# Expert weights requested one expert earlier, and each weight matrix split and awaited on its own

### What does this kernel compute?

```python
# L0: H = 256, weights of the two chosen experts are 1
_, idx = jax.lax.top_k(xf @ Wg + bg, 2)
mf = jax.nn.one_hot(idx, 8).sum(axis=-2)
h = gelu(jnp.einsum('td,edh->teh', xf, W1) + b1[None], approximate=False)
y = jnp.einsum('teh,ehd->ted', h, W2) + b2[None]
out = jnp.einsum('ted,te->td', y, mf)
# L2: H = 512, weights are the softmax of the two best scores
for e in range(8):
    h = relu(jnp.einsum('bsd,hd->bsh', x, W1[e]) + b1[e])
    y = jnp.einsum('bsh,dh->bsd', h, W2[e]) + b2[e]
    out = out + combine[..., e:e + 1] * y
```

### Which lines change?

Four things move. SyncE asks for the weights of expert e before the mixing row of e, and waits for them only on the split of expert e-2, so they follow the mixing row of e-1. GpSimd begins W1's split when the last up matmul of expert e-2 is done and W2's when its last down matmul is done. The first up matmul of an expert waits for W1's split alone, and the first down matmul has a new wait for W2's split. GpSimd counts `seen` once for a matrix and not once for an expert.

```diff
@@ moe_tensor: up, down
                 if (c, k) == (0, 0):
-                    pe.wait_ge(S("w_lo"), jj * 4 + (2 * (E * m + s + 1) + (4 if extra else 0)))
+                    pe.wait_ge(S("w_lo"), jj * 4 + (2 * (E * m + s) + 1 + (4 if extra else 0)))
                 pe.wait_ge(S("act_h"), at + 1)
...
             def down(jj, item):
                 i, s, c, k = item
+                if (c, k) == (0, 0):
+                    pe.wait_ge(S("w_lo"), jj * 4 + 2 * (E * m + s + 1))
                 pe.wait_ge(S("h_lo"), jj * per + (base + i + 1 + RING))
@@ moe_pool
-            def split(jj, s):
+            def split(jj, s, up=None, down=None):
                 pool.wait_ge(S(f"expert_w{s}"), jj * 32 + 32 + 32 * 4 * m)
-                pool.sem_inc(S("seen"), 1)
-                for w, raw in enumerate((w1_e[:, s, 0:H], w2_e[:, s, :, :].rearrange("p k d -> p (k d)")[:, 0:H])):
+                for w, (raw, name, used) in enumerate(
+                        ((w1_e[:, s, 0:H], "up", up),
+                         (w2_e[:, s, :, :].rearrange("p k d -> p (k d)")[:, 0:H], "down", down))):
+                    if used is not None:
+                        pool.wait_ge(S(name), used)
+                    pool.sem_inc(S("seen"), 1)
                     pool.tensor_copy(w_parts[:, s, w, 0, 0:H], raw).then_inc(S("w_hi"), 1)
                     pool.wait_ge(S("w_hi"), jj * 4 + (2 * (E * m + s) + w + 1))
                     pool.tensor_tensor(w_parts[:, s, w, 1, 0:H], raw, w_parts[:, s, w, 0, 0:H], ALU.subtract)\
...
             with pool.Fori(1, E // 2) as jj:
                 for s in range(2):
-
-                    pool.wait_ge(S("down"), (jj * 2 + s) * ITEMS[L] + (base - ITEMS[L] + RING))
-                    split(jj, s)
+                    split(jj, s, up=(jj * 2 + s) * ITEMS[L] + (base - ITEMS[L]),
+                          down=(jj * 2 + s) * ITEMS[L] + (base - ITEMS[L] + RING))
@@ moe_sync
                     e = jj * 2 + s
 
+                    sp.wait_ge(S("w_lo"), e * 2 + 2 * (E * m - 1))
+                    weights(e, s)
                     sp.wait_ge(S("prod"), e * ITEMS[L] + (base - ITEMS[L]))
                     mix(e, s)
-                    sp.wait_ge(S("w_lo"), e * 2 + 2 * (E * m - 1))
-                    weights(e, s)
```

### What does the profiler show before the change?

How to read it: one execution, slowest core, us unless ns; L and a number is a source line. 1 busy time by engine, 2 the same in 40 slices (tenths; PEclk the granted TensorE clock), 3 DMA queues, 4 the chain that set the end, 5 groups by cost and what they waited for, 6 DMA issues and landing times.

```text
span 1055.9 us, 15985 instructions
## 1 busy us (share of the span) xinstructions
PE 894.3 (85%) x4997; PEld 711.7 (67%) x4997; DVE 789.2 (75%) x1629; ACT 607.0 (57%) x1127; POOL 192.8 (18%) x175
## 2 busy tenths in 40 slices
PE   5997989969977788857968999999889999766568
PEld 4996777769943445434547777777589999622447
DVE  4896998758966786664357999999748899589541
ACT  5795788777654443332034888888686878234120
POOL 2001133100023445401020211121000000056400
PEclk9998999989996887667977999999979999789768
DMA  9910332000000000010001111220000000300001
GB/s 198 212 29 1 116 129 99 1 1 2 2 0 1 1 0 0 1 40 1 0 0 46 61 60 60 100 80 12 1 1 2 2 2 2 136 21 0 1 0 40
DMA packets 29399, 38.37 MB, mean 36 GB/s; under 512 B 4672, under 2 KB 25808, under 8 KB 27280
## 3 DMA queue, kind: packets, MB, share of 16 engines
q1 hardware_dynamic: 21024, 29.28, 8.4%
q0 software_dynamic: 8320, 8.39, 4.8%
HBM read 44.87 MB, written 1.18 MB: 44 GB/s over the span
## 4 chain that ended last, share of the span: by engine, by line
PE 66%; DVE 19%; issue 6%; ACT 4%; DMA 3%; POOL 2%; DVEq 0%; SPq 0%; ACTq 0%; POOLq 0%
PE ps L447 22%; PE ps L703 18%; PE ps L1371 4%; DVE h_parts L865 3%; DVE big L875 2%; DMA adjT<-in_adjT 2%; PE ps L1059 2%; DVE big L1251 2%; PE ps L1571 2%; PE ps L309 1%; DVE stats L269 1%; PE ps L422 1%; PE ps L990 1%; PE ps L385 1%; PE ps L670 1%
## 5 line engine op out<-in xcount | busy, mean ns | idle before, releaser
L447 PE MATMUL ps<-G,big 128*128 128x129 f32 x2048 | 239.9, 279 | 5.9 <-DVE big L572 5.8
L447 PEld LDWEIGHTS ps<-G,big 128*128 128x128 f32 x2048 | 236.4, 195 | 7.1 <-DVE big L572 5.2
L572 DVE SCALAR_TENSOR_TENSOR big<-big,F,adjT 128x512 f32<-128x512 f32 x256 | 184.9, 748 | 35.2 <-PE ps L447 13.8
L703 PE MATMUL ps<-hT_parts,w_parts 128*128 128x512 f32 x576 | 165.8, 399 | 8.1 <-POOL w_parts L897 5.6
L508 ACT ACTIVATE big<-ps,KF 128x512 f32<-128x512 f32 x256 | 159.5, 698 | 22.3 <-DVE big L572 18.7
L703 PE MATMUL ps<-h_parts,w_parts 128*128 128x512 f32 x576 | 163.9, 394 | 6.2 <-DVE h_parts L865 6.2
L865 DVE TENSOR_TENSOR h_parts<-big,h_parts 128x512 fp32r<-128x512 f32 x192 | 150.0, 782 | 1.1
L875 DVE TENSOR_TENSOR big<-big 128x512 f32<-128x512 f32 x192 | 138.0, 722 | 13.3 <-ACT big L790 10.7
L790 ACT ACTIVATE big<-ps,b_T 128x512 f32<-128x512 f32 x192 | 131.2, 687 | 19.1 <-PE ps L703 17.6
L783 ACT CAST h_parts<-big 128x512 fp32r<-128x512 f32 x192 | 118.3, 616 | 34.3 <-DVE big L875 34.0
L703 PEld LDWEIGHTS ps<-hT_parts,w_parts 128*128 128x128 f32 x576 | 110.2, 193 | 35.4 <-issue 6.6
(11 more groups left out here) (296 smaller groups left out, 1209.4 us busy)
## 6 DMA issues: line engine op xcount, KB each, us to landing
big<-comb_L SPq DMA_DIRECT2D x14, 1024.0 KB, 4.8
adjT<-in_adjT POOLq DMA_DIRECT2D x8, 1024.0 KB, 31.3
expert_in<-in_L_ffn_W SPq DMA_DIRECT2D x16, 256.0 KB, 5.1
adjT<-in_L_hyinT SPq DMA_DIRECT2D x1, 2336.0 KB, 10.3
expert_in<-in_L_ffn_W SPq DMA_DIRECT2D x16, 128.0 KB, 4.1
x<-in_x SPq DMA_DIRECT2D x4, 256.0 KB, 4.1
adjT<-in_L_hyoutT SPq DMA_DIRECT2D x1, 1024.0 KB, 6.6
out<-x SPq DMA_DIRECT2D x4, 256.0 KB, 2.3
```

Source lines behind the costliest of these rows:

```text
L447: mm = pe.matmul(ps[:, b0 + i // 2, i % 2 * VC:(i % 2 + 1) * VC], PR[:, j % SLOTS, i * P:(i + 1) * P], G[:, sign, j, :], start=(j == 0 and ...
L572: dve.scalar_tensor_tensor(PR[:, j % SLOTS, :], scaled[:, j % AHEAD, :], F[:, sign, j:j + 1], adjT[:, j, c * 512:(c + 1) * 512], ALU.min i ...
L703: mm = pe.matmul(out, w[p], xs[q], start=flags["first"] and step == 0, stop=flags["first"] and step == 2, skip_group_check=not flags["first"])
```

### How fast was the old version?

| | |
|---|---|
| time, median of 3 runs | 1058.81 us (1057.44 to 1059.81) |
| profiled execution: its time / its span | 1057.77 us / 1055.9 us |
| mean granted TensorE clock | 0.893 |
| busy: PE / DVE / ACT / POOL | 894.3 / 789.2 / 607.0 / 192.8 us |
| L0 mixture, 100 to 215 us: PE / DVE / ACT / POOL busy | 104.31 / 98.92 / 85.65 / 25.82 us |
| L2 mixture, 590 to 765 us: PE / DVE / ACT / POOL busy | 165.04 / 166.16 / 141.66 / 31.10 us |

### What was predicted before the run?

The change was taken to act where TensorE is fed in the first mixture: 2.4 us for two long waits, 0.4 for the short one and 0.7 for the clock, 3.5 us in all, giving 1055.3 us, range 1051.8 to 1058.8.

### Did it help?

Change in run time: -0.48%.

With the change the kernel took 1054.53 us (median of 5 runs, 1051.14 to 1054.66) against 1058.81 us (1057.44 to 1059.81). The ratio is 0.9952, with a 95% interval of 0.9935 to 0.9969: 3.3 to 6.9 us faster. The profiled execution of after took 1051.14 us, which is the fastest of its runs, so the profiled spans (1055.9 and 1049.3 us) differ by 6.6 us, more than the medians.

The account below looks back on a forecast made before the run.

Parts of the forecast that it names:

- the slow clock: Around the first mixture's third border, clock 0.89 of full speed over 15 us; 0.7 of 1.6 us counted as coming back.
- All three waits: First mixture, borders between expert pairs: up matmuls' idle 0.89, 2.37 and 2.39 us for the GpSimd-made low half should go.
- each long wait: First mixture, second and third borders: a long TensorE wait costs the pipeline about 1.2 us, 2.4 us for both.
- the short one: First mixture, first border: the short wait costs between nothing and its 0.9 us; 0.4 us was counted.
- GpSimd's splits were to be as many and as long: GpSimd's splits stay as many and as long, and slow VectorE as they do now; no gain counted.
- Nothing was expected in the second mixture: Second mixture: TensorE's waits show none for split weights there, so no gain was expected.
- two bursts of splits under a fuller pipeline: Splits hold VectorE up without slack, or clock falls elsewhere: two 1.6 us stretches, no gain, 1062 us; slower by over 0.2%: 0.08.

### Why was the prediction right on the time, and where its steps missed?

The prediction was 1055.3 us, 3.5 us less, with 1051.8 to 1058.8 as its range. 1054.53 us was measured. The time was right and the sum was put together wrongly: it laid all the gain in the first mixture stage, and two fifths of what the two stages gained came in the second. That the total came so near is in part luck: the waits in the first mixture gave 1.15 us where 2.8 were counted, and the slow clock and the second mixture made up for it.

The main cause: GpSimd's splits of the expert weights and VectorE's two-input instructions hold each other up, and the change cuts what that costs in both mixtures. With the splits cut to 8 columns and all else of the change kept, the kernel took 1044.76 us (ratio 0.9868 to before, 0.9834 to 0.9903), and an iteration of the first mixture took 21.78 us, which is TensorE's own pace. With full splits it takes 23.84 us after the change and 24.65 us before. In the first mixture a split that ended too late also stopped TensorE itself (two waits of 2.4 us before, none after); in the second only the hold on VectorE counted: TensorE's wait for VectorE fell from 0.86 us an expert to 0.39 or 0.55, and an expert from 22.9 to 22.6 us.

Point by point:

- All three waits of the up matmuls for split weights (0.89, 2.37 and 2.39 us) were to go. Right: the trace of after shows none.
- They were not to be worth their 5.6 us, because of the results in flight: 1.2 us for each long wait, 0.4 for the short one. Right in kind: the iterations with a long wait of 2.4 us became only 0.8 us shorter. With the order of the requests alone changed, an iteration with a wait of 1.00 us for split weights took 23.84 us, as long as with the whole change, where the same iteration has a wait of 1.1 us for VectorE. Too large in size: the two iterations gave 0.81 and 0.83 us, and the stretch up to the first border became 0.5 us longer (111.69 to 130.23 before, 111.87 to 130.90 after), where three matrices are split in it instead of two (18.4 and 18.5 us with two and 19.0 with three in the other kernels too). That is 1.15 us where 2.8 were counted.
- 0.7 us were to come back from a stretch of slow clock (0.89 over 15 us) behind the last wait. Too small for the profiled execution. From its last table load to the first update of `x` the first mixture took 30.7 us before, 29.2 and twice 29.3 us in three runs with waits for weights but at full clock there, and 28.7 us after. So the slow clock took about 1.5 us and waits and splits another 0.5. Both traces that run the first mixture in the old order have a stretch at 0.50 behind a long wait there, and the five others have none, a wait of 2.34 us in one of them included. That fits the prediction, but two executions don't show that the change is what brings these 1.5 of the 3.2 us.
- GpSimd's splits were to be as many and as long and to slow VectorE as before. This step failed. They are as many, and in the second mixture as long, but not as costly there. Before, both matrices of an expert were split in one burst of 5.4 us, over which VectorE took 2.6 to 2.7 us for each of two items against TensorE's 1.36. The four buffers between the engines couldn't cover that, and TensorE waited 0.86 us. Split in two bursts with 3.3 us between, VectorE was 0.3 to 0.5 us less behind at its worst and TensorE waits 0.39 or 0.55 us.
- Nothing was expected in the second mixture, as no matmul there waited for split weights. Wrong, by the step above: it gained 2.2 us (185.3 to 183.1). The wait for `h_parts` was in the rows of the trace, but its cause, GpSimd's burst just ahead of it, was not read. With the change in the second mixture alone that mixture took 183.0 us; with the whole change but one burst an expert it took 186.2 us, and with the whole change 183.1.
- Slower was to come about by two bursts of splits under a fuller pipeline. It was the reverse in the second mixture: one burst is the costly form.

Neither half of the change would have done in the second mixture. With the requests alone moved, the burst came 3 us earlier and the mixture took 186.7 us, 1.4 more than before; with the splits alone parted, both matrices landed too late to be split apart, and it took 185.2 us. In the first mixture each half removed much of the waits by itself: 96.2 and 95.2 us, against 98.6 before and 95.4 with both. About 1.4 us of what either half shows there is the slow clock in the last stretch of the kernel before (30.7 against 29.3 us) and not the waits. So the 3.2 us don't add up from parts.

The stages of the traces give 5.4 us, the medians 4.3, with 3.3 to 6.9 inside the interval. With the slow clock's 1.5 us left out, the traces give 3.9 us. What stays open: when the clock falls, in the first mixture and at the start of the second (there 6.75 and 6.77 us from transpose to up matmul in two traces, 5.3 to 5.4 us in the others); why VectorE falls further behind (2.9 us against 2.7) when a burst begins 3 us earlier, which costs 0.2 us an expert; and whether the gain in the second mixture is due to the pause between the two bursts or to the earlier start of the first, as no run has the one without the other.

### What carries over to other kernels?

Look for GpSimd's work ahead of a wait of TensorE for VectorE, not only for waits that name GpSimd. Where a side engine must hold VectorE up, give the work in pieces that the buffers downstream can absorb, each with time to catch up, and see that its data has landed before the first piece may start. A wait of TensorE isn't worth its length, as the buffers in flight cover part of it: here iterations of the first mixture with waits of 0.45, 1.80 and 2.37 us for split weights took 23.46, 23.90 and 24.65 us.

### What did the runs show of the hardware?

A GpSimd cast can be held for many instructions of VectorE. In the second mixture no cast of a full split took more than 1.11 us, with VectorE's starts mostly 0.61 and 0.75 us apart by turns. In the first mixture, where VectorE works off a backlog without a pause, single casts took up to 7.87 us. Timelines of the changed kernel, GpSimd and then VectorE over the same time:

```profile
140.00 7.85 POOL L901 CAST w_parts<-expert_in 128x256 fp32r<-128x256 f32 x1 [4.40 <-PE ps L703]
147.94 1.07 POOL L903 TENSOR_TENSOR w_parts<-expert_in,w_parts 128x256 fp32r<-128x256 f32 x1
```
```profile
146.32 0.68 DVE L877 TENSOR_TENSOR big<-big 128x512 f32<-128x512 f32 x1
146.92 0.68 DVE L867 TENSOR_TENSOR h_parts<-big,h_parts 128x512 fp32r<-128x512 f32 x1
147.52 0.88 DVE L877 TENSOR_TENSOR big<-big 128x512 f32<-128x512 f32 x1
148.33 1.23 DVE L867 TENSOR_TENSOR h_parts<-big,h_parts 128x512 fp32r<-128x512 f32 x1
```

The same cast took 0.39 us at its shortest, ahead of the loop. Here it took 7.85 us, while twelve instructions of VectorE followed each other every 0.60 us, and from then on the two took turns. It isn't the cast's own work: cut to 8 columns, the casts that begin at 116.59 and 138.37 us still took 6.20 and 4.95 us. What let it in at last isn't seen: VectorE's starts are 0.60 us apart up to the last one before. Nor is every such cast held: those at 127.25 and 590.54 of the same trace took 0.67 and 0.72 us with VectorE's starts as close. The Trainium skill, page "SBUF — State Buffer", section "Who interferes with whom", says that a VectorE instruction with two inputs in SBUF contends with a GpSimd instruction that reads SBUF. The trace agrees: both of VectorE's instructions here read two tiles of SBUF, and one of them goes from 0.68 to 1.78 us beside a GpSimd subtraction of 1.62 us. The page also says that whoever starts first holds the shared ports for the whole instruction; at this cast GpSimd did not get its turn at the end of an instruction either, twelve times over.

TensorE's granted clock fell to 0.50 of full speed, which is 1.2 GHz, behind some of its long waits and not behind others. Windows of 2 us of the kernel before, after a wait of 2.39 us, and of the run with the order of requests alone, after one of 2.34 us:

```profile
178.00:180.00 2.00, 1.62 (x6) 1.34 (x7) 1.40 (x2) 0.78 (x2) 0.25 (x1) 0.84 0.62 254
180.00:182.00 2.00, 2.00 (x7) 1.52 (x6) 0.45 (x1) 1.52 (x3) 0.00 (x0) 0.50 0.93 352
```
```profile
178.00:180.00 2.00, 1.90 (x8) 1.61 (x9) 1.12 (x2) 0.78 (x2) 0.00 (x0) 1.00 0.75 283
180.00:182.00 2.00, 2.00 (x10) 1.65 (x10) 0.72 (x2) 1.81 (x3) 0.00 (x0) 1.00 0.60 242
```

The wait of 2.37 us of the kernel before was followed by 15 us at the full clock as well. With the change in the second mixture alone, a wait of 3.75 us in the first was followed by 0.74 and 0.50 over the 4 us from 154. So waits of the same length, 2.34 to 2.39 us, are followed by the slow clock in one case and by the full clock in two.
